# Indirect DMAs that wait for the landing of the one two ahead, and the first experts' loads issued within the scatter

## The diff under test

The scatters of a block alternate between two semaphores, and so do the gathers. From the third of a block on, each waits until the one two ahead has landed; the first two of a block wait for the last two of the block before. The waits on TensorE's count of turned probabilities are gone. The loads of the first eight experts, which stood ahead of the scatter, are issued behind the first four blocks, two experts a block; all are awaited and announced at once behind the scatter.

```diff
-SCATTER_STEPS = 14
+LANES = 2
...
-        scattered = [sem(f"scattered{j}") for j in range(2)]
+        scattered = [[sem(f"scattered{j}_{k}") for k in range(LANES)] for j in range(2)]
...
-        rows_ready = [sem(f"rows_ready{j}") for j in range(ROWS)]
+        rows_ready = [[sem(f"rows_ready{j}_{k}") for k in range(LANES)] for j in range(ROWS)]
...
                 for k in range(K):
-                    n = j * K + k
-                    step = n * SCATTER_STEPS // (ROWS * K)
-                    if step != (n - 1) * SCATTER_STEPS // (ROWS * K) and not (isinstance(g, int) and g == 0 and step == 0):
-                        pool.wait_ge(probs_turned, SCATTER_STEPS * g + step)
+                    lane = k % LANES
+                    if k >= LANES:
+                        pool.wait_ge(scattered[j % 2][lane], 16 * ((K // LANES) * ((ROWS // 2) * g + j // 2) + k // LANES))
+                        pool.sem_inc(blocks_begun, 1)
+                    elif not (isinstance(g, int) and i == 0):
+                        pool.wait_ge(scattered[(j - 1) % 2][lane], 16 * (K // LANES) * ((ROWS // 2) * g + (j - 1) // 2 + 1))
                         pool.sem_inc(blocks_begun, 1)
                     pool.indirect_dma_start(slot_rows, bass.IndirectOffsetOnAxis(ap=idx_st[:, j, k:k + 1], axis=0),
-                                            x_out_st[:, j % 2, :], None).then_inc(scattered[j % 2], 16)
+                                            x_out_st[:, j % 2, :], None).then_inc(scattered[j % 2][k % LANES], 16)
 
             pool.wait_ge(slots_ready, 1)
-            load_expert(0, 0, True)
-            load_expert(1, 1, True)
-            with pool.Fori(1, RING // 2) as g:
-                for j in range(2):
-                    announce(j, g - 1)
-                    load_expert(j, 2 * g + j, True)
             pool.wait_ge(cleared, 16 * (SLOTS // (P * ZROWS)))
             stage_indices(0, 0, 0)
             for j in range(ROWS):
                 scatter(j, 0, first=j < 3)
+                for e in range(j * RING // ROWS, (j + 1) * RING // ROWS):
+                    load_expert(e % 2, e, True)
...
+            for j in range(2):
+                pool.wait_ge(weights_in[j], 48 * (RING // 2))
+            pool.sem_inc(experts_ready, RING - 2)
             with pool.Fori(RING // 2, E // 2) as g:
...
                 for k in range(K):
-                    step = (j * K + k) * 3 // K if isinstance(g, int) and g == 0 else 4 * j + k // 2 - 5
-                    if k % 2 == 0 and not (isinstance(g, int) and g == 0 and step == 0):
-                        pool.wait_ge(probs_turned, g * (ROWS * 4) + (HALF * NPAIR + step))
+                    lane = k % LANES
+                    if k >= LANES:
+                        pool.wait_ge(rows_ready[j][lane], 16 * ((K // LANES) * g + k // LANES))
+                        pool.sem_inc(blocks_begun, 1)
+                    elif not (isinstance(g, int) and i == 0):
+                        pool.wait_ge(rows_ready[(j - 1) % ROWS][lane], 16 * (K // LANES) * (g + (j - 1) // ROWS + 1))
                         pool.sem_inc(blocks_begun, 1)
                     pool.indirect_dma_start(rows_in[:, j, k, :], None, slot_outs,
                                             bass.IndirectOffsetOnAxis(ap=idx_st[:, j, k:k + 1], axis=0)
-                                            ).then_inc(rows_ready[j], 16)
+                                            ).then_inc(rows_ready[j][k % LANES], 16)
```

More of the change, by code:

```diff
@@ L366, in stage_scatter @@
                 if not first:
-                    sp.wait_ge(scattered[j], 16 * K * i)
+                    for lane in range(LANES):
+                        sp.wait_ge(scattered[j][lane], 16 * (K // LANES) * i)
                 sp.dma_start(x_out_st[:, j, :], xn_tiles[2 * i + j]).then_inc(scatter_in[j], 16)
@@ L378, in _ @@
             for j in range(2):
-                sp.wait_ge(scattered[j], 16 * K * NB // 2)
+                for lane in range(LANES):
+                    sp.wait_ge(scattered[j][lane], 16 * (K // LANES) * NB // 2)
             sp.wait_ge(probs_turned, HALF * NPAIR)
@@ L518, in scatter @@
                     if not first:
-                        pool.wait_ge(scattered[(j + 1) % 2], 16 * K * ((ROWS // 2) * g + (j - 3) // 2 + 1))
+                        for lane in range(LANES):
+                            pool.wait_ge(scattered[(j + 1) % 2][lane], 16 * (K // LANES) * ((ROWS // 2) * g + (j - 3) // 2 + 1))
+                            pool.sem_inc(blocks_begun, 1)
                     stage_indices((j + 1) % ROWS, i + 1, i + 1)
@@ L558, in announce_rows @@
             def announce_rows(j, g):
-                pool.wait_ge(rows_ready[j], 16 * K * (g + 1))
+                for lane in range(LANES):
+                    pool.wait_ge(rows_ready[j][lane], 16 * (K // LANES) * (g + 1))
+                    pool.sem_inc(blocks_begun, 1)
                 pool.sem_inc(rows_landed, 1)
@@ L565, in gather @@
                     if not first:
-                        pool.wait_ge(rows_ready[(j + 1) % ROWS], 16 * K * (g + (j + 1) // ROWS))
+                        for lane in range(LANES):
+                            pool.wait_ge(rows_ready[(j + 1) % ROWS][lane], 16 * (K // LANES) * (g + (j + 1) // ROWS))
+                            pool.sem_inc(blocks_begun, 1)
                     stage_indices((j + 1) % ROWS, i + 1, NB + i + 1)
@@ L587, in _ @@
             for j in range(2):
-                pool.wait_ge(scattered[j], 16 * K * (NB // 2))
+                for lane in range(LANES):
+                    pool.wait_ge(scattered[j][lane], 16 * (K // LANES) * (NB // 2))
             for j in range(YS):
```

## The program it belongs to

```python
x = L0_attn_x                                  # (4, 1024, 256) f32
xn = _layernorm(x)
x = x + _L0_attn_ref(xn, ...) + _L0_ffn_ref(xn, ...)

# _L0_ffn_ref: tidx, tw of shape (T, 8); w_dense has tw at [token, tidx]
def body(acc, ws):
    wg, wu, wdn, cw = ws                       # one of the 64 experts
    hmid = _silu(x @ wg) * (x @ wu)
    return acc + cw[:, None] * (hmid @ wdn), None
y, _ = jax.lax.scan(body, zeros, (We_gate, We_up, We_down, w_dense.T))
return y + _silu(x @ Ws_gate) * (x @ Ws_up) @ Ws_down
```

## Where the time went without the edit

| what | value |
|---|---|
| median time | 1543.87 us |
| profiled execution: its time / its span | 1544.73 us / 1543.2 us |
| granted TensorE clock, mean | 0.96 of full speed |
| busy: PE, DVE, ACT, POOL | 91%, 63%, 53%, 45% |
| PE busy, 200 to 500 us (first attention stage) | 100 of every 100 us |
| PE busy, 1100 to 1300 us (second attention stage) | 195.68 of 200 us |
| POOL busy in DMA_INDIRECT, scatter (L530) / gather (L581) | 249.5 us / 251.7 us, 256 each |
| DMA engines' busy share, 145 to 160 us / 200 to 500 us | 96 to 103% / 32 to 33% |

### One profiled run, no edit

How to read it: one execution, slowest core, us unless ns; L and a number is a source line. 1 busy time by engine, 2 the same in 40 slices (tenths; PEclk the granted TensorE clock), 3 DMA queues, 4 the chain that set the end, 5 groups by cost and what they waited for, 6 DMA issues and landing times.

```text
span 1543.2 us, 39500 instructions
## 1 busy us (share of the span) xinstructions
PE 1400.5 (91%) x10026; PEld 1275.6 (83%) x10027; DVE 967.8 (63%) x3597; ACT 823.9 (53%) x1792; POOL 689.0 (45%) x861
## 2 busy tenths in 40 slices
PE   4305999999999989999999999999899999999996
PEld 4304999999999978888888898989798888888885
DVE  6887566666666624444444444433688888888886
ACT  2102555555555556666666666666454554545553
POOL 5602677777777002223222222100575555555650
PEclk9557999999999989999999999999999999999998
DMA  7899433333333026777667666654233223222330
GB/s 232 351 406 392 148 117 112 116 110 113 116 110 106 0 86 205 224 213 219 213 208 223 205 212 219 194 156 155 83 112 89 82 86 90 83 87 82 88 89 28
DMA packets 154987, 237.64 MB, mean 154 GB/s; under 512 B 21825, under 2 KB 121922, under 8 KB 154946
## 3 DMA queue, kind: packets, MB, share of 16 engines
q1 hardware_dynamic: 121154, 144.82, 28.6%
q0 software_dynamic: 33792, 92.32, 18.9%
HBM read 111.24 MB, written 125.83 MB: 154 GB/s over the span
## 4 chain that ended last, share of the span: by engine, by line
PE 73%; DVE 15%; issue 7%; DVEq 2%; SPq 2%; ACT 1%; DMA 0%; ACTq 0%
PE psS L847 20%; PE psS L712 10%; PE psO L736 9%; PE psT L723 5%; PE psT L831 5%; PE psO L856 5%; PE psM L856 4%; DVE x_all L1429 3%; PE psQ L660 2%; PE psV L671 2%; PE psQ L681 2%; DVE sm L1383 2%; PE psV L700 1%; PE psM L776 1%; PE psM L747 1%
## 5 line engine op out<-in xcount | busy, mean ns | idle before, releaser
L847 PEld LDWEIGHTS psS<-sm,wt 128*128 128x128 f32 x2560 | 299.4, 192 | 40.4 <-ACT sm L1047 37.1
L847 PE MATMUL psS<-sm,wt 128*128 128x128 f32 x2560 | 325.5, 280 | 3.1 <-ACT sm L1047 1.4
L581 POOL DMA_INDIRECT shared_mem<-slot_outs,idx_st x256 | 251.7, 983 | 166.3 <-issue 107.5
L530 POOL DMA_INDIRECT slot_rows<-x_out_st,idx_st x256 | 249.5, 974 | 77.5 <-issue 69.7
L712 PE MATMUL psS<-kT,qz 128*128 128x256 f32 x1024 | 279.1, 395 | 3.7 <-DVE qz L1315 3.7
L980 ACT COPY prT<-psT 128x512 f32<-128x512 f32 x256 | 149.7, 585 | 221.3 <-PE psT L723 220.5
L972 ACT ACTIVATE pr<-sm,nmax 128x256 f32<-128x256 f32 x512 | 232.8, 505 | 58.8 <-DVE nmax L1383 58.7
L736 PEld LDWEIGHTS psO<-va,prT 128*128 128x128 f32 x2048 | 253.6, 192 | 4.0
L1062 ACT COPY wt<-shared_mem 128x512 f32 x320 | 197.9, 618 | 97.6 <-issue 95.7
L736 PE MATMUL psO<-va,prT 128*128 128x18 f32 x2048 | 248.4, 255 | 0.0
L507 POOL DMA_DIRECT2D shared_mem<-in_L_ffn_We_gate x64 | 46.0, 719 | 450.9 <-PE psM L856 213.9
(11 more groups left out here) (233 smaller groups left out, 1931.8 us busy)
## 6 DMA issues: line engine op xcount, KB each, us to landing
slot_rows<-wt SPq DMA_DIRECT2D x80, 512.0 KB, 5.0
pr<-slot_rows SPq DMA_DIRECT2D x160, 256.0 KB, 3.1
slot_outs<-sm SPq DMA_DIRECT2D x160, 256.0 KB, 2.5
shared_mem<-in_L_ffn_We_gate POOLq DMA_DIRECT2D x64, 128.0 KB, 3.5
shared_mem<-in_L_ffn_We_up POOLq DMA_DIRECT2D x64, 128.0 KB, 3.8
shared_mem<-in_L_ffn_We_down POOLq DMA_DIRECT2D x64, 128.0 KB, 3.8
x_all<-in_L_attn_x SPq DMA_DIRECT2D x4, 1024.0 KB, 9.5
xn_tiles<-sm SPq DMA_DIRECT2D x32, 128.0 KB, 1.7
```

Of the source, the lines that this page charges most:

```text
L530: pool.indirect_dma_start(slot_rows, bass.IndirectOffsetOnAxis(ap=idx_st[:, j, k:k + 1], axis=0), x_out_st[:, j % 2, :], None).then_inc(sc ...
L581: pool.indirect_dma_start(rows_in[:, j, k, :], None, slot_outs, bass.IndirectOffsetOnAxis(ap=idx_st[:, j, k:k + 1], axis=0)).then_inc(rows ...
L847: last = mm(psS[:, j % 2, (2 * a + n) * P:(2 * a + n + 1) * P], wt[j % 2][:, a, c, n * F:(n + 1) * F], xsT[:, j % 2, a, c, :], start=(c == ...
```

## Measured

Run time went up by 5.0%.

The changed kernel takes 1622.18 us (median of 8 runs, 1617.81 to 1627.52) against 1543.71 us for the kernel before (8 runs): a ratio of 1.0501, 95% interval 1.048 to 1.0522. It is slower by about 78 us. The profiled execution has a span of 1623.8 us against 1543.2 us, 80.6 us more.

A forecast was written before the change was run, and what follows sets the result against it. TensorE was taken to set the time in both attention stages, with GpSimd's scatter beside the first having some 50 us to spare. The sum was 1544 + 42 (scatter) + 14 (gather) = 1600 us, range 1558 to 1655 us.

The forecast's parts named there:

- The turn of a lane: In scatter and gather, a DMA waits for the one two ahead: about 3.3 us, so one scatter every 1.64 us.
- The loads amid the scatter: Eight experts' loads within the scatter, six issues of 0.7 us behind each of four blocks, add about 14 us.
- The scatter's lateness: The scatter ends near 595 us, its rows are needed by about 553 us, so experts start about 42 us late.
- The gather: In the second attention stage, gathers at 1.8 us each land last near 1550 us, adding some 14 us.
- The way to the other side: Landing takes 2.1 us, the scatter ends before 553 us, time stays about 1543 us; chance within 0.5% is 0.09.

## Afterwards

### Why the prediction was right, and where its sum fell short

The main cause of the 78 us is the distance of two. With each indirect DMA waiting for the fourth ahead in place of the second, and all else of the change kept, the kernel took 1542.6 us, the time of before (1542.75 us on the same chip). Two ahead makes GpSimd wait for landings: one scatter every 1.73 us in place of 1.30, one gather every 1.85 us in place of 1.66.

**The turn of a lane: right.** Forecast was that an indirect DMA lets the one two behind it start only after its landing and a delay. The prediction put this together from 2.45 us from start to landing and 0.84 us from release to start, 3.3 us, or 1.64 us a scatter. The 2.45 us were chosen below the 2.94 and 2.6 us between the last scatter of a block and the next issue of SyncE, without a reason given. The runs bear them out: 2.4 us to landing and a turn of 3.22 us; the blocks of eight without expert loads took mostly 13.0 to 13.4 us, 1.62 to 1.67 us a scatter. The 0.84 us had been read at a wait of the gather for TensorE; it held for waits on transfers too: a gather started at 1585.21 us, landed 2.80 us later at 1588.01 us, and the one it released started at 1588.83 us, 0.82 us on.

The Trainium skill, "DMA: Bandwidth & Descriptors", section "Anatomy of one DMA — SWDGE (gpsimd) path", gives about 2.0 us fixed plus bytes over 436e3 for a DMA of GpSimd; for 128 KB its estimate would be 2.3 us. This case's 2.4 us for the scatter agrees, and the gather's 2.8 us is above it. The section also says of the write's receipt, a part of this time, that HBM is the heaviest target. Here the gather into SBUF took longer to land than the scatter into HBM; the runs measure the landing as a whole, so what the receipt took in either is not shown.

**The loads amid the scatter: right in size.** Forecast were 14 us for six issues of 0.7 us behind each of four blocks. The product is 16.8 us, and the step from it to 14 us was not given. Those blocks took 16.5 to 16.7 us in place of about 13.2 us, 3.4 us each, 14 us in all, in exchange for a start at 157.1 in place of 166.4 us. With the loads put back ahead, and all else of the change kept, the last scatter started 7.5 us earlier and the time was 1618.3 us, a ratio of 1.0503 against 1.0501: no difference that the runs can tell.

**The scatter's lateness: right.** Forecast was an end near 595 us and experts 42 us late; the last scatter started at 597.0 us and the experts 45.3 us late. The scatter lasted 108.5 us longer and began 9.3 us earlier, so its last start came 99.2 us later; some 54 us of slack were used up first, and 45 us were left to pay. With the scatter alone changed the kernel took 1589.9 us, 47 us more.

**The gather: right in direction, too small.** Forecast was that the gathers' slower pace would end the kernel 14 us later. From the first gather to the end it took 36.0 us more in the profile; with the gather alone changed it took 30.9 us more in the profile and 33 us in time (1576.0 us). That is 17 to 22 us over the forecast, and most of the distance between the 1600 us forecast and the 1622 us measured.

The term was mis-sized in these ways. First, the pace: estimated 1.8 us, measured 1.85 us, since a gather lands after 2.8 us and its lane turns in 3.6 us. The last rows landed about 475 us behind the first gather; the forecast had 463 us (1550 less 1086.5). That is some 11 us. The 14 us were also low by the forecast's own numbers: the last sums began at 1532.7 us before, and rows that land at 1550 us put them off by 17 us.

Second, the forecast let gathered rows count at their landing and looked only at the last ones. The kernel announces a block's rows only after the next block's eight gathers are issued. Before, the announcements were early enough; now VectorE waits for them, 36.5 us in 19 waits, and as it works in program order, each wait holds up the attention work behind it and in the end TensorE. In the changed kernel the announcement of the 30th block at 1588.85 us set the end, 35.0 us behind it. Announcing each block six gathers earlier, with all else of the change, took 1612.0 us: 8 to 10 us back. The last sums then waited for the last rows themselves, and the stage was still 20 us longer than before: that is the price of the pace.

Third, the forecast put TensorE's clock at nothing. While TensorE waits more in this stage, its granted clock is 0.93 in the mean in place of 0.98, and the same matmuls keep it busy for 445.5 us in place of 429.4 us. In the last attention block this shows in the end itself: from VectorE's last sums within it to the final sums behind it 17.1 us passed in place of 13.0 us, at a clock of 0.50 for most of it. These 4 us vary from kernel to kernel: the same stretch took 13.9 us with the gather alone changed and 13.0 us with the loads put back. What the clock costs beyond them is not shown apart from the waits.

**The way to the other side.** The forecast named a landing of 2.1 us as what would leave the time as it was. It did not come: 2.4 and 2.8 us were measured.

### What to carry to other kernels

A wait for the transfer n ahead caps the issue rate at n transfers in each turn, the landing time plus the issuer's release-to-start time. Read both from the trace and set n so that the turn divided by n is below the time that the issuer needs for one anyway. Here 3.2 / 4 and 3.6 / 4 us are below 1.26 us, and 3.2 / 2 us is above it; three ahead was not run.

A stage beside the bottleneck has slack that can be measured, and what is over it is paid one for one: when the last scatter started 7.5 us earlier, the experts started 7.6 us earlier. When a producer slows down until its consumer waits, look at where it announces its work as well: an announcement that stands behind the next batch is late by that batch. And look at what the waits do to TensorE's granted clock: the same matmuls can cost more once it has to wait.

### What the runs showed of the hardware

An indirect DMA of 128 rows of 1 KB keeps GpSimd for 0.95 us and the next starts 0.30 us later, whether it has a semaphore wait that is already met or not (with four ahead, 192 of 256 scatters came behind a transfer's landing and still started 1.26 to 1.27 us apart). A wait that is not met costs 0.82 to 0.84 us from the release to the start. This is a large part of a lane's turn, a quarter of 3.2 us, though no view of the profile shows it as busy time.

The row of such an instruction does not show its transfer: in the changed kernel GpSimd's instruction took 0.96 us while landing took 2.4 to 2.8 us in the profiles that list it. The Trainium skill, "Perfetto Trace Analysis", section "DMA Instruction — SWDGE (GPSIMD)", says that the profiler's end is where the last descriptor is written and not where the data has moved. These rows agree.

Small waits of TensorE go with a lower granted clock. In the kernel before, none of the 36 stretches of 10 us from 1150 to 1510 us has a granted clock below 0.99; in the changed kernel 11 of the 44 from 1150 to 1590 us have, down to 0.58 from 1210 to 1220 us. With four ahead, where the waits are gone, the mean of the stage is 0.98 again.
